# Attention with three PSUM banks for transposed scores and one for outputs

## The diff under test

The output bank becomes one, and the bank that comes free is a third one for transposed scores; `RING` says which bank each takes, `LAST_USE` which exponential has to be done first. The output transposes and the transpose of the maxima move into the banks of the score tiles: at units 4 and 12 (`TURN_B`, `TURN_A`) they take one place in the ring of score tiles (`slot_of`, `turn_slot`), ahead of that unit's two score tiles. VectorE's normalisation moves to the same two units, ahead of their reductions, and counts in `max_done` like a reduction. ScalarE copies the outputs in the third place of unit 0 or 8, and the rows of maxima at the end of units 4 and 12.

```diff
-    SB, TB, OB = 0, 4, 6
+    SB, TB, OB = 0, 4, 7
...
+    SLOTS = QT * HG + 2
+    RING = [n % 3 for n in range(UNITS * HG - 1)] + [1]
+    LAST_USE = [max(m for m in range(n - 4, n) if RING[m] == RING[n]) for n in range(UNITS * HG)]
+
+    def slot_of(s):
+
+        return s + (1 if s >= FIRST_TILES else 0)
+
+    def turn_slot(half):
+        return FIRST_TILES if half == 0 else SLOTS - 1
...
-                    if not (isinstance(g, int) and n < 2):
-                        pe.wait_ge(exp_done, n - 1)
-                    pe.matmul(ps[:, TB + j % 2, :], kst[0:SROWS + MROWS, par, j, kt // 4, kt % 4 * P:(kt % 4 + 1) * P],
+                    at = u * HG + j
+                    if not (isinstance(g, int) and g * (UNITS * HG) + LAST_USE[at] < 0):
+                        pe.wait_ge(exp_done, g * (UNITS * HG) + (LAST_USE[at] + 1))
+                    pe.matmul(ps[:, TB + RING[at], :], kst[0:SROWS + MROWS, par, j, kt // 4, kt % 4 * P:(kt % 4 + 1) * P],
...
-                n = g * (QT * HG) + s
+                n = g * SLOTS + slot_of(s)
                 if not (isinstance(g, int) and n < 2):
                     pe.wait_ge(max_done, n - 1)
+                if s == FIRST_TILES + 1:
+                    pe.wait_ge(mrow_ready, g * 2 + 1)
+                if s == 1 and not (isinstance(g, int) and g == 0):
+                    pe.wait_ge(mrow_ready, g * 2)
...
-                    pe.wait_ge(mrow_ready, g * 2 + (half + 1))
+                if kt == 0 and not (isinstance(g, int) and g == 0 and half == 0):
+
+                    pe.wait_ge(o_copied, g * 2 + half)
...
+            def turn_over(g, half, first, last):
...
+                at = turn_slot(half)
+                bank = SB + 2 * (at % 2)
+                pe.wait_ge(max_done, g * SLOTS if last else g * SLOTS + (at - 1))
+                if not first:
+                    pe.wait_ge(o_copied, g * 2 + (half - 1))
+                    for t in range(QT // 2):
+                        done = pe.transpose(ps[:, bank, t * P:(t + 1) * P], osb[:, half, t * P:(t + 1) * P], keep.ident[:, :])
+                    done.then_inc(o_t, 1)
+                if not last:
+                    pe.wait_ge(neg_ready, g * 2 + (half + 1))
+                    pe.transpose(ps[0:2 * n, bank + 1, 0:P // 2].bitcast(BF16),
+                                 negm[:, half, :, :, :].rearrange("p a j q -> p (a j q)"), keep.identb[:, :]).then_inc(neg_t, 1)
...
+                    if u == TURN_B:
+                        turn_over(g, 1, first, False)
+                    if u == TURN_A:
+                        turn_over(g + 1, 0, False, last)
                     for tile in tiles:
                         scores(*tile)
...
-                    if u == 1 and not first:
-                        copy_outputs(g - 1, 1)
-                    if u == TURN_B + 1:
+                        if u == 0 and j == 2 and not first:
+                            copy_outputs(g - 1, 1)
+                        if u == QT and j == 2:
+                            copy_outputs(g, 0)
+                    if u == TURN_B:
                         rows_of_max(g, 1)
-                    if u == QT + 1:
-                        copy_outputs(g, 0)
-                    if u == TURN_A + 1 and not last:
+                    if u == TURN_A and not last:
                         rows_of_max(g + 1, 0)
...
+                    if u == TURN_B and not first:
+                        normalise(pair - (1 - par), 1 - par, 1)
+                    if u == TURN_A:
+                        normalise(pair, par, 0)
                     for n in range(2):
                         if u >= LAG and not last:
                             take_max(g + 1, 2 * (u - LAG) + n)
...
-                    if u == 2 and not first:
-                        normalise(pair - (1 - par), 1 - par, 1)
-                    if u == QT + 2:
-                        normalise(pair, par, 0)
```

More of the change, by code:

```diff
@@ L819, in attention_stage @@
     o_rec = sem("o_rec")
-    o_norm = sem("o_norm")
     in_row = [sem("in_row0"), sem("in_row1")]
@@ L907, in scores_t @@
                 for j in range(HG):
-                    n = g * (UNITS * HG) + (u * HG + j)
                     if j == 0 and u % QT == 0:
                         pe.wait_ge(mrow_in[half], g * (16 * MROWS) + 16 * MROWS)
-                    if not (isinstance(g, int) and n < 2):
-                        pe.wait_ge(exp_done, n - 1)
-                    pe.matmul(ps[:, TB + j % 2, :], kst[0:SROWS + MROWS, par, j, kt // 4, kt % 4 * P:(kt % 4 + 1) * P],
+                    at = u * HG + j
+                    if not (isinstance(g, int) and g * (UNITS * HG) + LAST_USE[at] < 0):
+                        pe.wait_ge(exp_done, g * (UNITS * HG) + (LAST_USE[at] + 1))
+                    pe.matmul(ps[:, TB + RING[at], :], kst[0:SROWS + MROWS, par, j, kt // 4, kt % 4 * P:(kt % 4 + 1) * P],
                               qst[0:SROWS + MROWS, par, half, j, :],
@@ L922, in scores @@
                 qt, j = s // HG, s % HG
-                n = g * (QT * HG) + s
+                n = g * SLOTS + slot_of(s)
                 if not (isinstance(g, int) and n < 2):
                     pe.wait_ge(max_done, n - 1)
+                if s == FIRST_TILES + 1:
+                    pe.wait_ge(mrow_ready, g * 2 + 1)
+                if s == 1 and not (isinstance(g, int) and g == 0):
+                    pe.wait_ge(mrow_ready, g * 2)
                 for half in range(2):
-                    last = pe.matmul(ps[:, SB + 2 * (s % 2) + half, :], qst[0:SROWS, par, qt // 4, j, qt % 4 * P:(qt % 4 + 1) * P],
+                    last = pe.matmul(ps[:, SB + 2 * (slot_of(s) % 2) + half, :], qst[0:SROWS, par, qt // 4, j, qt % 4 * P:(qt % 4 + 1) * P],
                                      kst[0:SROWS, par, j, half, :], start=True, stop=True)
@@ L934, in outputs @@
                     pe.wait_ge(values_in[par], turns * 16 + 16)
-                if kt == 0:
-                    pe.wait_ge(mrow_ready, g * 2 + (half + 1))
+                if kt == 0 and not (isinstance(g, int) and g == 0 and half == 0):
+                    pe.wait_ge(o_copied, g * 2 + half)
                 pe.wait_ge(exp_done, g * (UNITS * HG) + (u + 1) * HG)
                 for j in range(HG):
-                    last = pe.matmul(ps[VW * j:VW * j + DH + 1, OB + half, :], vgr[:, par, kt, j, :],
+                    last = pe.matmul(ps[VW * j:VW * j + DH + 1, OB, :], vgr[:, par, kt, j, :],
                                      pt[:, u % 2, j, :], start=(kt == 0), stop=(kt == QT - 1))
                 last.then_inc(pv_done, 1)
-            def turn_max(g, half):
+            def turn_over(g, half, first, last):
                 n = MROWS * HG * QT // 2
[L947 to L956, removed]
+                at = turn_slot(half)
[10 more added lines that the diff above has]
+                                 negm[:, half, :, :, :].rearrange("p a j q -> p (a j q)"), keep.identb[:, :]).then_inc(neg_t, 1)
             pe.wait_ge(s_const, 2)
@@ L961, in _ @@
                 scores(0, 0, s)
-            turn_max(0, 0)
+            turn_over(0, 0, True, False)
             for _ in scores_t(0, 0, 0, 0):
@@ L1013, in _ @@
             group(GROUPS - 1, 1, GROUPS // 2 - 1, False, True)
-            turn_outputs(GROUPS - 1, 1)
+            turn_over(GROUPS, 1, False, True)
         @block.scalar
@@ L1023, in rows_of_max @@
                     act.wait_ge(mrow_in[half], g * (16 * MROWS))
-                act.copy(mrow[:, half, :], ps[0:n, OB + half, 0:P // 2].bitcast(BF16)).then_inc(mrow_ready, 1)
+                act.copy(mrow[:, half, :], ps[0:n, SB + 2 * (turn_slot(half) % 2) + 1, 0:P // 2].bitcast(BF16)).then_inc(mrow_ready, 1)
             def copy_outputs(g, half):
@@ L1029, in copy_outputs @@
                     act.wait_ge(o_t, g * 2 + (half - 1))
-                act.copy(osb[:, half, :], ps[:, OB + half, :]).then_inc(o_copied, 1)
+                act.copy(osb[:, half, :], ps[:, OB, :]).then_inc(o_copied, 1)
             def group(g, first, last):
@@ L1038, in group @@
                         act.wait_ge(st_ready, g * (UNITS * HG) + (u * HG + j + 1))
-                        act.activation(pt[:, u % 2, j, :], ps[:, TB + j % 2, :], ACT.Exp, scale=SCALE).then_inc(exp_done, 1)
-                    if u == 1 and not first:
-                        copy_outputs(g - 1, 1)
-                    if u == TURN_B + 1:
+                        act.activation(pt[:, u % 2, j, :], ps[:, TB + RING[u * HG + j], :], ACT.Exp, scale=SCALE).then_inc(exp_done, 1)
+                        if u == 0 and j == 2 and not first:
[3 more added lines that the diff above has]
+                    if u == TURN_B:
                         rows_of_max(g, 1)
-                    if u == QT + 1:
-                        copy_outputs(g, 0)
-                    if u == TURN_A + 1 and not last:
+                    if u == TURN_A and not last:
                         rows_of_max(g + 1, 0)
@@ L1058, in _ @@
```

(19 more changed lines are left out.)

## The computation

```python
xn = layernorm(x)                                  # x: 4 x 1024 x 256, float32
# attention: 16 heads of 16, rotary positions on q and k
scores  = einsum('bhnd,bhmd->bhnm', q, k) / sqrt(256)
weights = softmax(scores, axis=-1)
inter   = einsum('bhnm,bhmd->bhnd', weights, v)
attn    = inter.transpose(0, 2, 1, 3).reshape(4, 1024, 256) @ Wo + bo
# mixture of 8 experts, each takes its 1024 best tokens of xn
X_e     = gelu(X_in @ W1 + b1) @ W2 + b2
return x + attn + scatter_add(gates * X_e)
```

## Where the time went without the edit

| what | value |
|---|---|
| time, median of 3 runs | 1503.06 us |
| the profiled execution: its time, its span | 1503.23 us, 1501.5 us |
| TensorE (PE) busy over the span | 1327.9 us (88%) |
| VectorE (DVE) busy | 1101.5 us (73%) |
| ScalarE (ACT) busy | 779.8 us (52%) |
| from 705 to 755 us, in the attention: PE, DVE, ACT busy | 48.66, 41.43, 37.35 of 50.00 us |
| granted TensorE clock in that stretch | 1.00 of full speed |

### Profiler output for the unedited kernel

How to read it: one execution, slowest core, us unless ns; L and a number is a source line. 1 busy time by engine, 2 the same in 40 slices (tenths; PEclk the granted TensorE clock), 3 DMA queues, 4 the chain that set the end, 5 groups by cost and what they waited for, 6 DMA issues and landing times. The chain is left out here.

```text
span 1501.5 us, 24534 instructions
## 1 busy us (share of the span) xinstructions
PE 1327.9 (88%) x7302; PEld 695.7 (46%) x7302; DVE 1101.5 (73%) x1619; ACT 779.8 (52%) x1334; POOL 502.0 (33%) x466
## 2 busy tenths in 40 slices
PE   5766627999999999999999999997859999999997
PEld 4544311233222222222222232231649889998897
DVE  6879996788888888888888888880445765577653
ACT  3613321577777777777777777777222341323310
POOL 2320006756676767500000000000323435454353
PEclk9876755999999999999999999999979999999999
DMA  5323265154255414431233213300661344434522
GB/s 174 108 46 98 91 149 90 33 83 69 50 79 86 71 54 72 75 42 26 32 50 42 36 22 50 50 1 1 206 206 22 100 113 88 85 77 102 114 29 29
DMA packets 109191, 110.68 MB, mean 74 GB/s; under 512 B 24017, under 2 KB 95452, under 8 KB 109152
## 3 DMA queue, kind: packets, MB, share of 16 engines
q1 hardware_dynamic: 86064, 88.53, 27.4%
q0 software_dynamic: 23088, 21.66, 8.8%
HBM read 67.00 MB, written 64.24 MB: 87 GB/s over the span
## 5 line engine op out<-in xcount | busy, mean ns | idle before, releaser
L1065 DVE TENSOR_REDUCE mx<-psum 128x1 f32<-128x1024 f32 x512 | 602.4, 1219 | 126.9 <-PE psum L927 125.9
L1039 ACT ACTIVATE pt<-psum 128x512 f32<-128x512 f32 x1024 | 568.0, 596 | 220.9 <-PE psum L915 215.6
L915 PE MATMUL psum<-qst,kst 99*128 99x512 bf16 x1024 | 336.5, 387 | 33.7 <-ACT pt L1039 20.1
L927 PE MATMUL psum<-kst,qst 96*128 96x512 bf16 x1024 | 276.9, 389 | 11.0 <-DVE mx L1065 6.8
L885 POOL DMA_INDIRECT slot_rows<-stage,where x256 | 250.6, 979 | 102.4 <-issue 68.2
L940 PE MATMUL psum<-pt,vgr 128*17 128x512 f32 x2048 | 271.8, 603 | 0.7 <-ACT pt L1039 0.7
L915 PEld LDWEIGHTS psum<-qst,kst 99*128 99x128 bf16 x1024 | 85.8, 97 | 381.1 <-ACT pt L1039 336.8
L1192 POOL COPY turn<-heads 128x256 f32 x32 | 16.7, 529 | 447.3 <-PEq L1216 423.3
L927 PEld LDWEIGHTS psum<-kst,qst 96*128 96x128 bf16 x1024 | 97.2, 98 | 140.6 <-DVE mx L1065 35.6
L1410 PE MATMUL psum<-w_high,h_high 128*128 128x256 f32 x512 | 145.5, 284 | 0.0
L1410 PE MATMUL psum<-w_high,h_low 128*128 128x256 f32 x512 | 144.9, 283 | 0.0
(11 more groups left out here) (142 smaller groups left out, 1286.2 us busy)
## 6 DMA issues: line engine op xcount, KB each, us to landing
w<-in_W SPq DMA_DIRECT2D x16, 1024.0 KB, 7.2
qst<-q_parts SPq DMA_DIRECT2D x192, 64.0 KB
kst<-k_parts SPq DMA_DIRECT2D x96, 128.0 KB
rows<-slot_rows SPq DMA_DIRECT2D x8, 1060.0 KB, 5.7
q_parts<-parts SPq DMA_DIRECT2D x16, 384.0 KB, 2.7
k_parts<-parts SPq DMA_DIRECT2D x16, 384.0 KB, 3.4
vgr<-values SPq DMA_DIRECT2D x16, 272.0 KB, 2.4
stage<-xrow POOLq DMA_DIRECT2D x32, 132.5 KB, 2.5
```

Of the source, the lines that this page charges most:

```text
L915: pe.matmul(ps[:, TB + j % 2, :], kst[0:SROWS + MROWS, par, j, kt // 4, kt % 4 * P:(kt % 4 + 1) * P], qst[0:SROWS + MROWS, par, half, j, : ...
L927: last = pe.matmul(ps[:, SB + 2 * (s % 2) + half, :], qst[0:SROWS, par, qt // 4, j, qt % 4 * P:(qt % 4 + 1) * P], kst[0:SROWS, par, j, hal ...
L1039: act.activation(pt[:, u % 2, j, :], ps[:, TB + j % 2, :], ACT.Exp, scale=SCALE).then_inc(exp_done, 1)
L1065: dve.tensor_reduce(mx[:, qt // 4, j, qt % 4:qt % 4 + 1], ps[:, SB + 2 * (s % 2):SB + 2 * (s % 2) + 2, :] .rearrange("p b n -> p (b n)"), ...
```

## Measured

Run time went up by 1.6%.

The kernel after takes 1527.22 us (median of 4 runs, 1525.25 to 1531.44) against 1503.68 us before (median of 4, 1502.06 to 1504.42): 1.0162 times as long, 95% interval 1.0138 to 1.0185. The change costs 23.5 us. The profiled execution has a span of 1529.3 us, 27.8 us above that of before.

What follows compares the result with a forecast made beforehand. The prediction took TensorE's order of work in the attention stage as the bound. Fifteen groups losing 0.9 us each, 13.5 us, less 6 in the last, gave plus 7.5 us: 1510 us, range 1496 to 1521.

Steps and rivals of the forecast that it cites:

- The step that failed: Unit 4 of each group: transfers set the 0.96 us wait for the stacks; savings in units 0 to 3 only lengthen it.
- That the wait is set by the transfers: Unit 4 of each group: TensorE's wait for the stacks, 0.96 us, is set by the transfers.
- The third bank's gain in a plain unit: Transposed scores in each unit: a third bank removes the third score's wait for an exponential, about 0.05 us a unit.
- The gain in the last group: Last group, no maxima left: units fall from about 2.85 to 2.35 us with three banks, twelve times, 6 us saved.
- The price of the transposes and the normalisation ahead of the score tiles: TensorE waits for the last reduction, split and normalisation: about 1.6 us lost at unit 12, 1.1 at unit 4.
- The sum without the clock: Whole kernel: fifteen groups lose 0.9 us each, 13.5 us, less 6 in the last group: plus 7.5 us.
- The way to a gain that the prediction named: Third score's stall costs over 0.05 us: units fall to 2.75 us, about 13 us more saved, near 1497; faster 0.23.

## Looking back

### Why the prediction was wrong

The direction held and the time did not: 1510 us was forecast, with 1496 to 1521 as the range, and 1527.22 measured. The step that failed is the one on the wait for the stacks, the queries and keys of the next group, at unit 4 of each group: that what the change saves in units 0 to 3 "only lengthens" this wait. The wait was taken as time lost in the wait alone, and TensorE's clock as full behind it. The longer wait had a second price, which the sum put at nothing: behind it TensorE ran at half clock, at a cost of some 16 to 17 us.

- **The main cause.** Of 14 waits for the stacks after, 13 were followed by a stretch at a lower clock (means over 8 us of 0.79 or 0.57); in the group at 795 us the outputs of a unit took 1.81 instead of 1.05 us in it. With eight matmuls that nothing reads put into that wait, and the rest of the kernel as it was, the clock stayed at 1.00 behind all 14 and the time fell by 17.2 us, from 1527.22 to 1510.03. Against the kernel before, measured beside each, the loss fell from 23.5 to 7.2 us, so some 16 to 17 us of it are the clock. The kernel before, with its load held back by two transposed scores and its order of work as it was, showed the same fall behind 13 of its 14 waits: they grew by 18.6 us in all, and the time by 42.8, to 1545.62 us.
- **What the Trainium skill has on it.** The Trainium skill, in TensorE: Matmul & The Clock Gate, section "HAM oscillation — how this bites in real kernels", tells of a kernel whose wait for DMA ahead of each tile throttles TensorE anew, so that every tile starts at the low clock and the price is paid each time. The trace agrees in 13 of 14 groups that the price is paid anew. It differs in two points: the waits here, 1.62 to 2.51 us, are shorter than that kernel's, which the Trainium skill's drawing there puts at about 3 to 5 us; and the work did not start at the low clock, as the clock still read 1.00 from 795 to 797 us, behind the wait that ended at 795.17.
- **That the wait is set by the transfers: right.** From the issue of a group's first load to the release of TensorE it was 902.67 to 918.49 us before and 779.49 to 795.17 after, 15.8 and 15.7 us. The waits were 0.59 to 1.39 us before and 1.62 to 2.51 us after. Nothing that was saved ahead of it reached the end.
- **The third bank's gain in a plain unit, forecast at 0.05 us: right.** A unit went from 2.87 to 2.82 us. With two banks the third score of a unit waited for the exponential two places back. Its weight load stood 0.37 us for that before (at 784.87 us), and in the plain unit after no such wait is left.
- **The gain in the last group, forecast as 2.85 to 2.35 us a unit: right.** The outputs of two units in a row start 2.39 us apart after (1063.58 and 1065.97 us) and 2.87 us before (1040.75 and 1043.62). There no score tiles hide the wait for the exponential, so the third bank is worth half a microsecond a unit, against 0.05 elsewhere.
- **The price of the transposes and the normalisation ahead of the score tiles, forecast at 1.6 us in unit 12 and 1.1 in unit 4: right in size.** Unit 12 took 4.32 us, 1.50 above a plain one. At unit 4, with the eight matmuls in the wait and so at full clock, the second pair of transposed scores came 2.27 us behind the release (781.99 to 784.26), against 1.09 in the kernel before (918.49 to 919.58): 1.18 lost.
- **The sum without the clock: right.** It was plus 7.5 us. With the clock held up by the eight matmuls the kernel stood 7.2 us above before; that the two are so close is in part luck, as four runs of that kernel spread over 2.8 us. Group by group it holds too: from one wait's end to the next it took 49.90 us (732.09 to 781.99) against 48.91 before (723.03 to 771.94), 1.0 more where 0.9 was forecast.
- **The way to a gain that the prediction named**, a plain unit of 2.75 us, did not come: it took 2.82. Another way to no loss was shown by earlier loads. With a quarter of the stacks loaded half a group earlier in both kernels, after took 1485.01 and before 1489.34 us: where nothing waits for the stacks, the change is no loss. That it is a gain there is not certain, as the two intervals of the ratio to the kernel before overlap.

Why the clock stayed up behind one wait of 2.16 us and stayed down twice as long behind two others, of 2.18 and 2.45 us, in the same execution, is open. The length of the wait alone does not decide it: one of 1.62 us was followed by a fall.

### What to carry to other kernels

Ahead of a wait that is set by a transfer, a faster stretch can be worse than worthless: look what the longer idle time does to TensorE behind it, by the lengths of the same matmuls and by the granted clock in windows of a few microseconds. Take such a wait away first (here a quarter of the loads, free half a group earlier, gave 13.5 us to the kernel before and 42.2 us to the kernel after), and judge a change of the order of work only then. A transpose put ahead of the work of a unit waits for its operands in full (0.56 us for the split of the maxima in the unit 12 shown); in the kernel before, the transpose of the maxima stood behind that work, and no wait of TensorE for them shows in the attention.

### What the runs showed of the hardware

TensorE's clock fell to half behind idle times of 1.62 to 2.93 us, 13 times of 14 in the kernel after and 13 of 14 in the kernel before with later loads; the two that were not followed by a fall were 2.16 and 1.70 us long. Behind the 14 waits of the kernel before, of 0.59 to 1.39 us, it did not fall. The fall comes late and outlasts its cause: after the wait that ended at 795.17 us the clock was still 1.00 up to 797 us, then 0.51, though TensorE was already at work, and it was full again by 801 us. The page of the profile does not show it: its row of clocks, in 40 slices of 38 us, reads the same tenths before and after, and only the core's mean, 0.938 against 0.924, differs.
